# First attention layer: the relation term of each edge's score on ScalarE instead of VectorE

### What does this kernel compute?

```python
def _L1_gnn_ref(x, src, dst, edge_weight, Wk, bk, Wq, bq, Wv, bv, rel_att, rel_msg):
    k = (x @ Wk.T + bk).reshape(N, H, dk)
    q = (x @ Wq.T + bq).reshape(N, H, dk)
    v = (x @ Wv.T + bv).reshape(N, H, dk)
    qp = edge_weight[:, None, None] * rel_att[None]
    att = ((q[dst] + qp) * k[src]).sum(-1) * inv_sqrt_dk
    val = jnp.einsum('ehd,hdk->ehk', v[src], rel_msg)
    m = jax.ops.segment_max(att, dst, num_segments=N)
    e = jnp.exp(att - m[dst])
    s = jax.ops.segment_sum(e, dst, num_segments=N)
    w = e / s[dst]
    h = jax.ops.segment_sum(w[..., None] * val, dst, num_segments=N)
    return jax.nn.relu(h.reshape(N, D))
```

### What was edited?

The first attention layer passes a buffer `term` to the shared function `attend`. ScalarE copies the weights of a chunk's edges to a small tile, and makes the relation term with one activation a tile (16 a chunk, each 128x8, the edge's weight as the scale) after the quad's gathers have landed: quad 0 of a chunk ahead of the exponentials of the chunk before, quads 1 to 3 behind them. VectorE waits for ScalarE's count before it scores a quad, and has three operations a quad instead of four. The buffer grows from one quad to a chunk.

```diff
-                weighed, weighed_a, summed, added = (
-                    sem(name + n) for n in ("_weighed", "_weighed_a", "_summed", "_added"))
+                weighed, weighed_a, summed, added, fetched, termed = (
+                    sem(name + n) for n in ("_weighed", "_weighed_a", "_summed", "_added", "_fetched", "_termed"))
+                if term is not None:
+                    wgt = SB(st, name + "_wgt", [P, CH])
...
+                        def terms(c, q):
+                            act.wait_ge(got[c.r][q], c.uses * (16 * G))
+                            wait(act, scored, c.n * 4 + (q - 3))
+                            for u in range(4 * q, 4 * q + 4):
+                                ins = act.activation(term[:, u, :], gat[:, c.r, u, 2 * D:KV], ACT.Copy, scale=wgt[:, u:u + 1])
+                            ins.then_inc(termed, 1)
+
                         def slot(i, p):
-                            m = Chunk(i, p).before(1)
-                            if not m.there:
-                                return
+                            c, m = Chunk(i, p), Chunk(i, p).before(1)
+                            if c.there and term is not None:
+                                wait(act, termed, c.n * 4)
+                                act.copy(wgt[:], ew[:, bass.ds(c.n * CH, CH)]).then_inc(fetched, 1)
+                                act.wait_ge(fetched, c.n + 1)
+                                terms(c, 0)
+                            if m.there:
+                                weights(m)
+                            if c.there and term is not None:
+                                for q in range(1, 4):
+                                    terms(c, q)
...
                             dve.wait_ge(spread, c.n * 4 + (q + 1))
+                            if term is not None:
+                                dve.wait_ge(termed, c.n * 4 + (q + 1))
                             wait(dve, scored, c.n * 4 + q if by_quad else c.n)
...
-            tmp = SB(st, "l1_tmp", [P, G, H1])
+            tmp = SB(st, "l1_tmp", [P, CH, H1])
 
             def score(dve, ch, c, q, rows, ps_q, sc):
                 got = rows[:, 4 * q:4 * q + 4, :]
-                ch.start(dve.tensor_tensor(tmp[:], got[:, :, 2 * D:KV],
-                                           ew[:, bass.ds(c.n * CH + 4 * q, G)].unsqueeze(2).to_broadcast([P, G, H1]),
-                                           ALU.mult))
                 ch.link(dve.tensor_tensor(prod[:], got[:, :, 0:D],
                                           ps_q[:, q % 2, :].rearrange("p (g d) -> p g d", g=G), ALU.mult))
                 ch.link(dve.tensor_reduce(red[:], prod[:].rearrange("p g (h d) -> p g h d", h=H1), AX.X, ALU.add))
                 return dve.tensor_tensor(sc.rearrange("p (h t) -> p t h", t=CH)[:, 4 * q:4 * q + 4, :],
-                                         red[:], tmp[:], ALU.add)
+                                         red[:], tmp[:, 4 * q:4 * q + 4, :], ALU.add)
```

More of the change, by code:

```diff
@@ L1005, in attend @@
         def attend(name, table, wt, heads, node_rows, node_at, wn, banks_w, acc, score, n_score, by_quad, weights_at, fades, n_fades,
-                   weigh_vector, weigh_scalar=None, wide=False):
+                   weigh_vector, weigh_scalar=None, wide=False, term=None):
             R = heads * CH
@@ L1234, in _, with weights @@
                     def _(act):
-                        def slot(i, p):
-                            m = Chunk(i, p).before(1)
-                            if not m.there:
-                                return
+                        def terms(c, q):
[4 more added lines that the diff above has]
+                            ins.then_inc(termed, 1)
+                        def slot(i, p):
+                            c, m = Chunk(i, p), Chunk(i, p).before(1)
[9 more added lines that the diff above has]
+                                    terms(c, q)
+                        def weights(m):
                             act.wait_ge(lowered, m.n * 2 + 2)
@@ L1828, in weigh @@
                 return dve.tensor_tensor(v, v, rows[:, :, 2 * D:KV].unsqueeze(3).to_broadcast([P, G, H1, DK]), ALU.mult)
-            attend("l1e", t_kv, KV, H1, work[:, 0:NB * KQ], (KQ, KV), D, D + H1, acc, score, 3, True, weights_at, fades, 2, weigh)
+            attend("l1e", t_kv, KV, H1, work[:, 0:NB * KQ], (KQ, KV), D, D + H1, acc, score, 2, True, weights_at, fades, 2, weigh,
+                   term=tmp)
             h_all = work[:, 0:NB * D]
```

### Where does the old version spend its time?

The page is one execution under the profiler, slowest core; times in us unless marked ns, Lnnn a source line. Parts: engine busy times, 40 slices in busy tenths (PEclk is TensorE's granted clock), DMA queues, the critical chain, the costliest instruction groups (busy, mean ns, idle before and its releaser), DMA issues. The chain is left out here.

```text
span 3910.6 us, 57844 instructions
## 1 busy us (share of the span) xinstructions
PE 2510.9 (64%) x11073; PEld 1902.6 (49%) x11074; DVE 2288.4 (59%) x5939; ACT 1065.7 (27%) x2839; POOL 2114.1 (54%) x2382
## 2 busy tenths in 40 slices
PE   3355554456666638888859638888888545566554
PEld 2344444256656535655538425555555434445432
DVE  5655555367777754444439676666666545555433
ACT  0344444200000015444420434545454200000011
POOL 0577777076676606777750035555554047777600
PEclk9556566666666657787879768888888766655566
DMA  9566667266665613444427156666676034444500
GB/s 188 172 226 229 221 231 204 68 190 187 190 188 180 180 21 113 118 115 117 115 87 241 50 167 206 214 206 213 204 218 178 19 92 130 134 131 129 111 0 17
DMA packets 365511, 586.58 MB, mean 150 GB/s; under 512 B 111888, under 2 KB 197201, under 8 KB 361745
## 3 DMA queue, kind: packets, MB, share of 16 engines
q1 hardware_dynamic: 267809, 314.48, 26.6%
q0 software_dynamic: 93760, 250.83, 23.1%
q10 hardware_dynamic: 3872, 20.48, 1.6%
HBM read 438.05 MB, written 153.91 MB: 151 GB/s over the span
## 5 line engine op out<-in xcount | busy, mean ns | idle before, releaser
L1075 POOL DMA_INDIRECT l3e_gat<-t_z,l3e_idx x416 | 407.6, 980 | 295.3 <-PE l3e_ps_o L1154 173.0
L1154 PE MATMUL l3e_ps_o<-l3e_gat,l3e_hot 128*128 128x258 f32 x1664 | 506.2, 452 | 88.1 <-DVE l3e_gat L2382 73.1
L1075 POOL DMA_INDIRECT l1e_gat<-t_kv,l1e_idx x416 | 405.4, 975 | 180.1 <-issue 116.4
L1974 POOL DMA_INDIRECT t_msg<-l2m_msg,l2m_idx x416 | 408.6, 982 | 129.0 <-issue 81.2
L776 POOL DMA_INDIRECT l0e_gat<-t_hr,l0e_idx x416 | 413.5, 994 | 112.7 <-issue 92.7
L1075 POOL DMA_INDIRECT l3f_gat<-t_zo,l3f_idx x416 | 405.4, 975 | 123.7 <-issue 109.4
L1154 PEld LDWEIGHTS l3e_ps_o<-l3e_gat,l3e_hot 128*128 128x128 f32 x1664 | 348.2, 224 | 213.7 <-ACT l3e_gat L2388 99.4
L1267 DVE TENSOR_TENSOR work<-work,l3e_ps_o 128x516 f32 x416 | 287.1, 690 | 189.1 <-PE l3e_ps_o L1154 179.6
L2388 ACT ACTIVATE l3e_gat<-l3e_gat 128x128 f32<-128x128 f32 x1248 | 366.9, 389 | 0.0
L951 PE MATMUL l0e_ps_o<-l0e_gat,l0e_hot 128*128 128x128 f32 x832 | 189.6, 399 | 243.3 <-ACT l0e_gat L970 242.6
L951 PEld LDWEIGHTS l0e_ps_o<-l0e_gat,l0e_hot 128*128 128x128 f32 x832 | 161.9, 290 | 282.3 <-issue 224.3
(11 more groups left out here) (492 smaller groups left out, 4748.1 us busy)
## 6 DMA issues: line engine op xcount, KB each, us to landing
t_msg<-l0e_blank SPq DMA_DIRECT2D x26, 1056.0 KB, 4.7
t_hot<-l0e_hot SPq DMA_DIRECT2D x104, 256.0 KB
t_hot_t<-l0e_hot_t SPq DMA_DIRECT2D x104, 256.0 KB
l1e_hot_t<-t_hot_t SPq DMA_DIRECT2D x104, 256.0 KB, 3.2
l1e_hot<-t_hot SPq DMA_DIRECT2D x104, 256.0 KB, 2.8
l2m_hot_t<-t_hot_t SPq DMA_DIRECT2D x104, 256.0 KB
l3e_hot<-t_hot SPq DMA_DIRECT2D x104, 256.0 KB, 2.7
l3f_hot<-t_hot SPq DMA_DIRECT2D x104, 256.0 KB, 2.9
```

What stands on the lines that cost most here:

```text
L1075: pool.indirect_dma_start(out=gat[:, p, u, :], out_offset=None, in_=table, in_offset=bass.IndirectOffsetOnAxis(ap=idx[:, p, u:u + 1], axis ...
L1154: ins = pe.matmul(ps_o[:, b + k, 0:banks_w], lhsT=lhs, rhs=gat[:, m.r, u, k * banks_w:(k + 1) * banks_w], start=True, stop=True)
L1974: pool.indirect_dma_start(out=t_msg, out_offset=bass.IndirectOffsetOnAxis(ap=idx[:, q, u:u + 1], axis=0), in_=msg[:, q, u, :], in_offset=N ...
```

### How fast was the old version?

| what | value |
|---|---|
| median of 3 runs | 3910.51 us (3907.79 to 3918.66) |
| the profiled execution's own time | 3912.45 us |
| its span | 3910.6 us |
| VectorE busy, whole span | 2288.4 us (59%) |
| TensorE busy, whole span | 2510.9 us (64%) |
| ScalarE busy, whole span | 1065.7 us (27%) |
| GpSimd busy, whole span | 2114.1 us (54%) |
| the layer's edge loop, 784 to 1391 us: VectorE busy | 458.87 us of 607.00 |
| the same stretch: TensorE, GpSimd, ScalarE busy | 406.05, 407.15, 14.90 us |

### Did it help?

The kernel needs nearly the same time, 0.33% less.

The changed kernel took 3899.59 us, the median of 7 runs (3892.32 to 3901.63), against 3910.51 us for the kernel before, also of 7 runs. The ratio, taken over all runs, is 0.9967, with a 95% interval of 0.9953 to 0.998: 13 us less, between 8 and 18 (the two medians lie 10.9 us apart). The profiled execution took 3901.05 us with a span of 3899.2 us.

A forecast was written before the change was run, and what follows sets the result against it. The prediction took VectorE to bound the first attention layer's edge loop. 11.4 us saved, less 3 for extra waits and 1 for late quad 3 terms, gave about 7 us less: 3903 us, range 3894 to 3914.

The forecast's parts named there:

- VectorE sets the pace: First attention layer's edge loop, 607 us: VectorE busy 459 us, scoring quads without waiting for gathers; TensorE and GpSimd wait for it.
- the product holds the chain for only 0.11 us, and 104 of them for 11.4 us: VectorE's 128x32 product, one a quad: 191 ns long but overlapping the product behind it, so removal saves 11.4 us, not 20.
- the price of the waits: VectorE's queue after a score: it already passes some waits in 0.21 us; from this 0.06 us was estimated for one more.
- One more wait in VectorE's queue, 0.06 us at two quads a chunk, 3 us: One more semaphore wait a quad on VectorE, hidden behind long operations, showing at two quads a chunk: 3 us back.
- ScalarE's terms for quad 3 would be ready just in time: Quad 3's last gather lands at 1092.7, terms ready 1093.5, wanted 1093.9; some chunks miss: 0.05 us a chunk, 1 us.
- 4 us for the handover: First layer's edge loop: 3 us for VectorE's extra waits and 1 us for quad 3's terms coming late in some chunks.
- within 0.3%: Whole kernel's time within 0.3% of the time before, chance 0.67; faster by more 0.2, slower by more 0.13.

### Why was the prediction right in its range, and where its steps were wrong?

**The main cause.** The kernel became 13 us faster (17 when measured again) because one small product a quad left VectorE, whose instructions set the pace of this layer's edge loop. With that product left out and nothing put on ScalarE the kernel was 24 us faster; with ScalarE's work and waits in place but the product also kept on VectorE, it was 7 us slower than before. The gain is the difference of these two: 24 us from VectorE, less 7 to 11 us for the handover, that is for ScalarE's activations and VectorE's waits for them.

**VectorE sets the pace: right.** Two further products a quad on VectorE, 208 in all, made the kernel 19 us slower (22 us in the loop of the trace). In the stretch from 862 to 1282 us, 18 chunks, VectorE waited only for TensorE, for its own results and for what is listed as issue (nothing that the profile shows), in the kernel before (us in total, times, the longest):

```profile
DVE l1e_gat L1828 <- issue: 18.8, 18, 1.3
DVE l1e_rx L1288 <- PE l1e_ps_m L1189: 10.5, 13, 1.0
DVE l_acc L1324 <- DVE l_acc L1267: 7.4, 18, 0.4
DVE l1e_col L1306 <- PE l1e_ps_m L1197: 4.7, 11, 0.4
DVE l_tmp L1810 <- DVE l1e_sc L1816: 4.0, 19, 0.2
DVE l_acc L1267 <- PE l1e_ps_o L1159: 1.6, 8, 0.2
```

The largest of them has nothing to do with the change: 18.8 us, 1.0 us a chunk, ahead of the product with v (L1828), and 18.9 us in the changed kernel. At this place of the code VectorE reads 12 block numbers into registers. No run tests that this is what the time goes on, but 26 chunks of it are 27 us, as much as the relation product was worth.

**That the product holds the chain for only 0.11 us, and 104 of them for 11.4 us: the step that failed.** Left out, the product was worth 24 us, twice that. The 0.11 us from the product's start to the next start is right, and the two further products confirm it (19 to 22 us over 208, 0.09 to 0.11 us each). But the product also started late. Its weights' address was worked out from the loop counter, and when the same product read a fixed address, it started 0.10 us sooner at three of four quads and the kernel was 11 us faster (6 to 15). So what left the chain is 0.21 us at three quads and 0.10 us at the one where a 0.69 us operation ahead hides the address work: 26 x (3 x 0.21 + 0.10) = 19 us of the 24. The trace before held the hint: 0.21 us idle ahead of the product behind a score, which the prediction read as the price of the waits. With the fixed address, and the same waits, it was 0.11 us.

The Trainium skill, on the page "Perfetto Trace Analysis" (section "Optimizing Scalar/DVE Operations"), gives the fixed overhead of an operation on data as engine-busy time, and says that the latency in a profile is about twice this, since the half in which the write is acknowledged overlaps with the next instruction. The trace agrees for this small operation: it is 191 ns long, and the next starts 0.11 us after its start. The 0.10 us ahead of the start is another matter, and the run with the fixed address showed it.

**One more wait in VectorE's queue, 0.06 us at two quads a chunk, 3 us: reckoned too dear.** From a score's start to the next operation's start it is 0.32 us without the wait and 0.34 with it, and 0.21 against 0.24 us idle with the product kept: 0.02 to 0.03 us. By the medians of the gaps it is 0.03 us at quads 0 and 3, 0.01 at quad 2 and nothing at quad 1: 26 x 0.07 = 1.8 us.

**That ScalarE's terms for quad 3 would be ready just in time, with some 0.4 us to spare and 1 us lost in all: right in steady state, and more room than reckoned, but the first chunk was left out.** The median room was 2.0 us. The prediction worked from one of the two tightest chunks of the trace before: 5.0 us lie there between the issue of the quad's last gather and its score, and the median of the middle chunks is 7.0 us. In the traced execution VectorE waited for ScalarE in one of the middle chunks, 2.2 us, of which 0.9 us is ScalarE's. Where VectorE has nothing else to do, in the first chunk, ScalarE's time adds to the wait for the gather: the stretch to the first chunk's last score grew from 27.8 to 28.8 us (from 27.1 us with the product left out). Together with the extra waits the prediction allowed 4 us for the handover, and it costs 7 to 11. ScalarE's activations were also longer than the 178 ns taken from the exponential, 289 ns, but four of them last 0.87 us, near the 0.72 reckoned.

**Where the 7 to 11 us went, as far as the traces show.** The extra waits are 1.8 us and the first chunk is 1.7 to 2.0 us (two traces of the changed kernel, against the one with the product left out). One late quad is 0.7 to 2.2 us. A fourth part was in nobody's sum: in every second chunk the fourth addition ahead of quad 2's score starts 0.57 us after the third, and in the kernel before and the one without the product 0.44 us after it; 12 times 0.13 us are 1.6 us. In the kernel before:

```profile
952.99 1.61 DVE L1267 TENSOR_TENSOR l_acc<-l_acc,l1e_ps_o 128x136 f32 x4 [0.20 <-PE l1e_ps_o L1159]
```

and in the changed kernel:

```profile
958.82 1.17 DVE L1286 TENSOR_TENSOR l_acc<-l_acc,l1e_ps_o 128x136 f32 x3 [0.30 <-PE l1e_ps_o L1161]
960.25 0.29 DVE L1286 TENSOR_TENSOR l_acc<-l_acc,l1e_ps_o 128x136 f32 x1 [0.26 <-DVE l_acc L1286]
```

It is there in both traces of the changed kernel and with one activation a quad, and its cause is open. Together these are 6 to 8 us.

**The rest lies in waits for TensorE, and is not all accounted for.** By the gaps in front of the four products 0.66 us a chunk left the chain in the changed kernel, and the chunk became 0.51 us shorter. The other way about, with the product left out a chunk became 0.94 us shorter, more than the 0.73 us of its gaps. VectorE's waits of the changed kernel in the same stretch:

```profile
DVE l1e_rx L1309 <- PE l1e_ps_m L1191: 8.6, 10, 1.0
...
DVE l_acc L1286 <- PE l1e_ps_o L1161: 4.4, 17, 0.3
DVE l1e_col L1327 <- PE l1e_ps_m L1199: 4.3, 10, 0.4
DVE l_acc L1286 <- DVE l_acc L1286: 2.8, 10, 0.5
DVE l_prod L1831 <- ACT l_tmp L1241: 2.2, 1, 2.2
```

and the first of them with the product left out:

```profile
DVE l1e_rx L1288 <- PE l1e_ps_m L1189: 5.6, 9, 1.0
```

Before the additions VectorE waited 1.6 us in 18 chunks for TensorE's sums, and now 4.4 us. The wait for TensorE's row matmuls was 10.5 us before, 8.6 us in the changed kernel and 5.6 us with the product left out. It changes from chunk to chunk with TensorE's clock. In the kernel before, TensorE's eight sum matmuls just ahead took 1.19 us from 914.64 us on, where the granted clock was 1.00 (2.4 GHz, 913.8 to 916.6 us), and VectorE did not wait; before the row matmuls near 1193 us they took 2.17 us at a granted clock of 0.50 (1.2 GHz, 1190.7 to 1193 us), and VectorE waited 1.0 us. The granted clock of 862 to 1282 us was 0.68 of full speed before and 0.70 in both the changed kernel and the one without the product; why is left open, and no run here fixes the clock. So some 5 us of the differences between kernels may be of this kind.

**The forecast.** 3903 us against 3899.59 us measured, inside the range of 3894 to 3914. That it came so near is luck: two terms were both too small, the gain (11.4 us for 24) and the cost (4 us for 7 to 11), and their difference was forecast at 7 us and measured at 13 and 17. The likeliest outcome was given as "within 0.3%", with 0.67; the ratio of 0.9967, and 0.9956 the second time, lies just beyond that line, though both intervals reach back over it.

### What carries over to other kernels?

Take the price of a small operation in a serial chain from the start of the one ahead of it to the start of the one behind it, not from its own start: the idle time in front of it may be its own, here 0.10 us for an address worked out from the loop counter. When such an operation is moved to an idle engine, subtract the handover where the receiver already waits for data, since there the new engine's time adds to the wait in full. Before moving an operation, see whether it is its address that costs: a fixed address alone gave 11 us here, against 13 and 17 us for the whole move. That kernel reads the wrong weights; a correct one with a fixed address was not built.

### What did the runs show of the hardware?

- A VectorE operation of 128x32 elements in float32 lasts 0.19 us and takes 0.10 to 0.11 us of the chain when another follows; it starts 0.08 us before a longer operation ahead of it ends.
- An address worked out from the loop counter delays such an operation by 0.10 us behind a short operation (0.21 against 0.11 us after the score) and by nothing behind one of 0.69 us; two further products with the same address behind the first cost 0.10 us each and no more.
- One more wait on a semaphore that is already there costs VectorE 0.02 to 0.03 us behind a short operation (0.32 against 0.34 us from start to start, 0.21 against 0.24 us idle).
- A ScalarE activation of 128x8 elements from a gathered tile with a scale on each partition lasts 0.29 us, four in a row 0.87 us; one of 128x32 elements lasts 0.32 us.
- TensorE's eight 128x136 sum matmuls in float32 take 1.19 us at a granted clock of 1.00 and 2.17 us at 0.50, and the wait of VectorE behind them goes from nothing to 1.0 us.
